# Gate inputs of a mixing layer in natural order, and another order of steps in the attention bodies

**Profile.** The page is one execution under the profiler, slowest core; times in us unless marked ns, Lnnn a source line. Parts: engine busy times, 40 slices in busy tenths (PEclk is TensorE's granted clock), DMA queues, the critical chain, the costliest instruction groups (busy, mean ns, idle before and its releaser), DMA issues.

```text
span 233.7 us, 6368 instructions
## 1 busy us (share of the span) xinstructions
PE 195.9 (84%) x2552; PEld 157.2 (67%) x2552; DVE 141.3 (60%) x647; ACT 97.0 (42%) x192; POOL 72.9 (31%) x77
## 2 busy tenths in 40 slices
PE   0268999979978984997896998979897868999994
PEld 0167887967758653886785876767676657646774
DVE  1576715642499679357576776859676788643001
ACT  2435597326350122251452434344443409438430
POOL 6050292000000014365554453645364515501000
PEclk9999999999997996599599999999999967999999
DMA  6639200000000000000000000000000000000112
GB/s 164 160 83 361 101 0 1 3 0 0 3 0 0 3 0 1 3 3 0 3 3 1 4 3 3 4 3 4 3 0 4 3 3 0 4 0 0 36 34 67
DMA packets 7183, 6.24 MB, mean 27 GB/s; under 512 B 4641, under 2 KB 6914, under 8 KB 7026
## 3 DMA queue, kind: packets, MB, share of 16 engines
q1 hardware_dynamic: 5586, 4.57, 6.8%
q10 hardware_dynamic: 1344, 0.77, 1.4%
q0 software_dynamic: 224, 0.49, 0.7%
HBM read 5.05 MB, written 0.79 MB: 25 GB/s over the span
## 4 chain that ended last, share of the span: by engine, by line
PE 63%; DVE 20%; ACT 6%; issue 5%; DMA 3%; SPq 1%; DVEq 0%; ACTq 0%
PE bank L907 7%; DVE shown L1229 7%; PE pair L879 6%; PE bank L894 5%; PE bank L997 5%; PE bank L1007 5%; PE bank L641 4%; PE bank L923 4%; DMA x<-in_x 3%; PE bank L735 3%; DVE qm L1241 2%; DVE den L1250 2%; PE bank L706 2%; PE pair L735 2%; ACT vaug L605 2%
## 5 line engine op out<-in xcount | busy, mean ns | idle before, releaser
L419 POOL TENSOR_TENSOR shown<-shown,nm 128x512 f32<-128x512 f32 x48 | 49.8, 1042 | 108.4 <-DVE nm L1229 108.0
L1229 DVE CUSTOM_DVE_ANT_0 shown<-bank,bias_sb 128x128 f32<-128x128 f32 x192 | 43.7, 285 | 25.2 <-PE bank L907 12.8
L567 ACT ACTIVATE prob<-bank 128x512 f32<-128x512 f32 x48 | 28.5, 596 | 58.9 <-PE bank L907 58.9
L907 PE MATMUL bank<-cst,shown 128*128 128x128 f32 x192 | 34.0, 304 | 1.2 <-POOL shown L419 1.2
L907 PEld LDWEIGHTS bank<-cst,shown 128*128 128x128 f32 x192 | 23.5, 154 | 4.3 <-POOL shown L419 1.6
L894 PE MATMUL bank<-kc,qm 32*128 32x128 f32 x384 | 20.8, 305 | 4.4 <-DVE nm L1229 3.9
L923 PE MATMUL bank<-prob,vaug 128*32 128x32 f32 (+1 forms) x1152 | 22.8, 217 | 0.6 <-ACT prob L567 0.6
L923 PEld LDWEIGHTS bank<-prob,vaug 128*32 128x32 f32 x1152 | 16.1, 118 | 10.1 <-issue 5.1
L894 PEld LDWEIGHTS bank<-kc,qm 32*128 32x128 f32 x384 | 17.7, 206 | 6.0 <-DVE nm L1229 4.3
L1250 DVE RECIPROCAL den<-pair 128x128 f32<-128x128 f32 x16 | 15.3, 954 | 7.0 <-PE pair L938 7.0
L879 PE MATMUL pair<-wval_sb,xT 97*128 97x96 f32 x96 | 13.7, 297 | 3.6 <-DVE x_sb L1259 2.7
(11 more groups left out here) (141 smaller groups left out, 329.9 us busy)
## 6 DMA issues: line engine op xcount, KB each, us to landing
bias_sb<-in_bias SPq DMA_DIRECT2D x1, 1536.0 KB, 9.0
x<-in_x SPq DMA_DIRECT2D x4, 192.0 KB, 5.1
x_sb<-in_x SPq DMA_DIRECT2D x4, 192.0 KB, 4.4
out<-x SPq DMA_DIRECT2D x4, 192.0 KB, 2.1
vaug<-in_lw ACTq DMA_DIRECT2D x1, 384.0 KB, 6.1
w_sb<-in_w POOLq DMA_DIRECT2D x2, 144.0 KB, 5.8
vaug<-in_ow ACTq DMA_DIRECT2D x1, 192.0 KB, 7.0
ob_sb<-in_obs SPq DMA_DIRECT2D x1, 192.0 KB, 8.0
```

The costliest lines, as they stand in the source:

```text
L419: nc.gpsimd.tensor_tensor(shown[u % 3][:, :, :], shown[u % 3][:, :, :], nm[u % 3][:, :].unsqueeze(2).to_broadcast([P, HALF, P]), ALU.subtr ...
L567: act.activation(prob[u % 3][:, :, :, :].rearrange("p h i q -> p (h i q)"), p_t[u % 2][:, :], ACT.Exp).then_inc(p_done, 1)
L907: mm = pe.transpose(p_t[u % 2][:, h * P:(h + 1) * P], shown[u % 3][:, h, :], ident)
L1229: last = nc.vector.tensor_tensor_reduce(shown[u % 3][:, h, :], p_s[u % 3][:, h * P:(h + 1) * P], bias_sb[:, g, f * HALF + h, :], 1.0, LEAS ...
```

**Old kernel.**

| what | value |
|---|---|
| measured, median of 3 | 235.64 us |
| the profiled execution, its time | 235.49 us |
| its span | 233.7 us |
| mean granted TensorE clock | 0.941 |
| TensorE busy | 195.9 us (84%) |
| VectorE busy | 141.3 us (60%) |
| ScalarE busy | 97.0 us (42%) |
| GpSimd busy | 72.9 us (31%) |
| one strip of `biased` (L1229; four make a unit) | 285 ns, x192 |
| one reciprocal of the denominators (L1250) | 954 ns, x16 |
| one filler matmul of keep_clock (L641) | 597 ns, x24; each call issues two |

**Task.**

```python
# layer 0: x is (8, 16, 16, 96); D1 = 192
xn = srms(x)
u = silu(xn @ Wu + bu)
v = silu(xn @ Wv + bv).reshape(b, H, W, NH, HD).transpose(0, 3, 1, 2, 4)
out = tno_apply(v, a_h, -3) + tno_apply(v, a_w, -2)   # Toeplitz mixing along rows and columns
x = (u * out) @ Wo + bo + x                           # u * out is the gate
# layer 1: neighbourhood attention, 12 heads of 8, window 7x7
h = neighborhood_attention(layer_norm(x, ln1_g, ln1_b), w_qkv, b_qkv, rpb, w_proj, b_proj, 12, 7)
x = x + h
y = layer_norm(x, ln2_g, ln2_b)
x = x + gelu(y @ w1 + b1) @ w2 + b2
```

**Patch.** wsum and u_sb are laid out in natural order (image, row, column). ScalarE evacuates gates and back transposes through a view that writes them so, VectorE's adds go through the matching view, and the gates become plain slices. In all bodies the order on TensorE becomes turned(1), project_v, attend(0), turned(2), sums(1), and output(1) comes behind attend(2); VectorE takes biased(5) ahead of divided(1). In the first bodies the value projection of image 0 and its evacuation move behind the first scores, fillers are added, and VectorE's statistics, inverse roots and normed of the layer norm move.

```diff
@@ -298,20 +298,18 @@
         def added_view(t, i):
 
             if i < 4:
-                return t[:, 0:A_COLS].rearrange("c (u h b) -> c h u b", u=W, h=H)[:, 4 * i:4 * i + 4]
-            return t[:, A_COLS:].rearrange("c (u h b) -> c h u b", u=W, h=B_ROWS)[:, 4 * (i - 4):4 * (i - 4) + 4]
-
-        def pair_view(t, blk, c):
-
-            if blk == 0:
-                return t[:, 0:A_COLS].rearrange("c (u h b) -> c b h u", u=W, h=H)[:, 2 * c:2 * c + 2]
-            return t[:, A_COLS:].rearrange("c (u h b) -> c b h u", u=W, h=B_ROWS)[:, 2 * c:2 * c + 2]
-
-        def pair_natural(t, blk, c):
-
-            if blk == 0:
-                return t[:, 0:A_COLS].rearrange("c (b h u) -> c b h u", b=B, h=H)[:, 2 * c:2 * c + 2]
-            return t[:, A_COLS:].rearrange("c (b h u) -> c b h u", b=B, h=B_ROWS)[:, 2 * c:2 * c + 2]
+                return t[:, 0:A_COLS].rearrange("c (b h u) -> c h u b", b=B, h=H)[:, 4 * i:4 * i + 4]
+            return t[:, A_COLS:].rearrange("c (b h u) -> c h u b", b=B, h=B_ROWS)[:, 4 * (i - 4):4 * (i - 4) + 4]
+
+        def column_view(t, k):
+
+            if k < 4:
+                return t[:, 0:A_COLS].rearrange("c (b h u) -> c u h b", b=B, h=H)[:, 4 * k:4 * k + 4]
+            return t[:, A_COLS:].rearrange("c (b h u) -> c u h b", b=B, h=B_ROWS)[:, 8 * (k - 4):8 * (k - 4) + 8]
+
+        def columns_psum(t, k):
+
+            return t.rearrange("p (u h b) -> p u h b", u=4 if k < 4 else 8, b=B)
 
         def rpe_col(net, j):
             return vec[:, V_RPE + V_NET * net + j:V_RPE + V_NET * net + j + 1]
@@ -355,7 +353,9 @@
 
         def gate(eng, blk, c):
 
-            return eng.tensor_tensor(pair_natural(gated, blk, c), pair_view(wsum, blk, c), pair_view(u_sb, blk, c), ALU.mult)
+            n = (A_COLS, A_COLS // 2)[blk] // CHUNKS
+            cols = slice(A_COLS * blk + n * c, A_COLS * blk + n * c + n)
+            return eng.tensor_tensor(gated[:, cols], wsum[:, cols], u_sb[:, cols], ALU.mult)
 
         block = ctx.enter_context(nc.Block())
 
@@ -480,7 +480,7 @@
 
                 act.wait_ge(s_u, k + 1)
                 col = V_BU + (k > 3)
-                act.activation(u_sb[:, k * 512:(k + 1) * 512], ring_bank("gates", k)[:, :], ACT.Silu,
+                act.activation(column_view(u_sb, k), columns_psum(ring_bank("gates", k)[:, :], k), ACT.Silu,
                                bias=vec[:, col:col + 1]).then_inc(s_ue, 1)
 
             def turned_out(j):
@@ -525,7 +525,7 @@
             def back_out(k):
 
                 act.wait_ge(s_back, BACK_ORDER.index(k) + 1)
-                act.activation(wsum[:, k * 512:(k + 1) * 512], back_bank[BACK_ORDER.index(k) % 4][:, :], ACT.Copy).then_inc(s_wsum, 1)
+                act.activation(column_view(wsum, k), columns_psum(back_bank[BACK_ORDER.index(k) % 4][:, :], k), ACT.Copy).then_inc(s_wsum, 1)
 
             for m in (0, 2, 4):
                 conv_out(m)
@@ -573,6 +573,20 @@
                         wait(act, on_done, 2 * bo + f - 1)
                         act.activation(weighted[:, f * P:(f + 1) * P], p_o[f], ACT.Copy).then_inc(weighted_done, 1)
 
+                def values(b, k):
+
+                    if b is None:
+                        return
+                    act.wait_ge(v_ready, b + 1)
+                    if is_turn(b, 0) or is_turn(b, 1):
+                        act.wait_ge(s_init, 2 * b + 2)
+                    wait(act, pv_done, UNITS * (b - 1))
+                    for g in range(GROUPS):
+                        last = act.activation(
+                            vaug[k][:, :, HG * g:HG * g + HG, HD * g:HD * g + HD],
+                            p_v[:, :, HG * HD * g:HG * HD * (g + 1)].rearrange("p j (n d) -> p j n d", n=HG), ACT.Copy)
+                    last.then_inc(v_done, 1)
+
                 def keys():
 
                     if bp is not None:
@@ -581,6 +595,9 @@
                         act.activation(kc[p][:, :], p_qk[0:C, IMG:2 * IMG], ACT.Copy).then_inc(k_done, 1)
 
                 weigh(0)
+                if is_turn(bs, 0):
+                    root(1, CHUNKS, CHUNKS)
+                    values(bs, 1 - p)
                 if is_turn(bp, 3) or is_turn(bp, 4):
                     gained(bp - 1, s_lt, V_LN1G, V_LN1B, s_lte)
                 exp(bo, 4)
@@ -596,20 +613,10 @@
                 exp(bs, 1)
                 if is_turn(bs, B - 1):
                     root(0, CHUNKS - 1, 2 * CHUNKS - 1)
-                if bp is not None:
-                    act.wait_ge(v_ready, bp + 1)
-                    if is_turn(bp, 0) or is_turn(bp, 1):
-                        act.wait_ge(s_init, 2 * bp + 2)
-                    wait(act, pv_done, UNITS * (bp - 1))
-                    for g in range(GROUPS):
-                        last = act.activation(
-                            vaug[p][:, :, HG * g:HG * g + HG, HD * g:HD * g + HD],
-                            p_v[:, :, HG * HD * g:HG * HD * (g + 1)].rearrange("p j (n d) -> p j n d", n=HG), ACT.Copy)
-                    last.then_inc(v_done, 1)
+                if not is_turn(bp, 0):
+                    values(bp, p)
                 exp(bs, 2)
                 exp(bs, 3)
-                if is_turn(bp, 0):
-                    root(1, CHUNKS, CHUNKS)
                 if is_turn(bp, 1):
                     gained(1, s_lt, V_LN1G, V_LN1B, s_lte)
 
@@ -869,14 +876,14 @@
                                        xT[:, bp * IMG:(bp + 1) * IMG], start=True, stop=True)
                     mm.then_inc(qk_ready, 1)
 
-                def project_v():
-                    if bp is None:
+                def project_v(b):
+                    if b is None:
                         return
-                    pe.wait_ge(q_done, bp + 1)
+                    pe.wait_ge(q_done, b + 1)
                     if bo is not None:
                         pe.wait_ge(x2_done, 2 * bo + 1)
                     for j, r0 in enumerate(WINDOWS):
-                        mm = pe.matmul(p_v[:, j, 0:C], xT[:, bp * IMG + r0 * W:bp * IMG + r0 * W + P], wval_sb[0:C + 1, :],
+                        mm = pe.matmul(p_v[:, j, 0:C], xT[:, b * IMG + r0 * W:b * IMG + r0 * W + P], wval_sb[0:C + 1, :],
                                        start=True, stop=True)
                     mm.then_inc(v_ready, 1)
 
@@ -947,6 +954,8 @@
 
                 ln2 = is_turn(bo, B - 1)
                 scores(0)
+                if is_turn(bs, 0):
+                    project_v(bs)
                 if is_turn(bp, 3) or is_turn(bp, 4):
                     pe.wait_ge(v_done, bp)
                     transposes(bp - 1, V_LN1G, s_lt, s_lte, s_ln)
@@ -961,6 +970,8 @@
                 project()
                 if is_turn(bp, 0):
                     keep_clock(3)
+                if is_turn(bs, 0):
+                    keep_clock(2, p_t[1])
                 attend(bo, 4, p)
                 if ln2:
                     for c in range(1, CHUNKS - 1):
@@ -968,14 +979,17 @@
                 turned(bs, 0)
                 output(0)
                 attend(bo, 5, p)
+                if is_turn(bs, 0):
+                    keep_clock(2, p_t[1])
                 scores(1)
+                turned(bs, 1)
                 if ln2:
                     keep_clock(1)
-                project_v()
-                turned(bs, 1)
+                if not is_turn(bp, 0):
+                    project_v(bp)
                 attend(bs, 0, 1 - p)
+                turned(bs, 2)
                 sums(1)
-                turned(bs, 2)
                 attend(bs, 1, 1 - p)
                 turned(bs, 3)
                 if is_turn(bp, 1):
@@ -983,8 +997,8 @@
                     transposes(1, V_LN1G, s_lt, s_lte, s_ln)
                 if ln2:
                     keep_clock(3)
+                attend(bs, 2, 1 - p)
                 output(1)
-                attend(bs, 2, 1 - p)
 
             images(body)
 
@@ -1216,6 +1230,7 @@
             summed_up(3)
             dve.wait_ge(s_x1, CHUNKS)
             statistics(1, x1)
+            statistics(2, x1)
 
             def body(bp, bs, bo, p):
                 def biased(u):
@@ -1262,17 +1277,15 @@
                     dve.wait_ge(s_bias, 16)
                 ln2 = is_turn(bs, B - 1)
                 biased(0)
-                if is_turn(bp, 1):
-                    inverse_roots(1, CHUNKS, 2)
                 biased(1)
                 divided(0)
                 if ln2:
                     statistics(0, x_sb)
                     statistics(1, x_sb)
                 biased(2)
+                queries()
                 if is_turn(bp, 1):
-                    normed(1, x1, s_ln)
-                queries()
+                    inverse_roots(1, CHUNKS, 2)
                 if is_turn(bp, 2) or is_turn(bp, 3):
                     normed(bp, x1, s_ln)
                 if is_turn(bo, 0) or is_turn(bo, 1):
@@ -1281,14 +1294,15 @@
                 if ln2:
                     statistics(2, x_sb)
                 if is_turn(bp, 0):
-                    statistics(2, x1)
```

(4 more changed lines are left out.)

**Forecast.** TensorE was taken to bound the attention, with waits in each body. Terms of 5 + 3.5 + 2 = 10.5 us, of which 9.5 kept, gave 235.6 - 9.5 = 226.1 us, range 222.5 to 230.

**Effect.** New time over old: 0.9497, so faster.

The changed kernel took 224.58 us (median of four executions, 222.23 to 224.64) against 235.42 us before (235.12 to 237.52). The ratio is 0.9497, with a 95% interval of 0.9414 to 0.9580: faster by 5%. Its profiled execution took 224.53 us, with a span of 222.7 us and a mean granted clock of 0.981 (before 235.49 us, 233.7 us and 0.941). The executions of one kernel differ by 2 us and more, with their granted clock, so a ratio counts only those within 1.5% of the fastest of their kernel, which leaves three of fifteen (231.60 to 234.95 us) of the kernel before in the last two experiments, and leaves out one execution of an experiment that was disturbed throughout (615.43 us).

The account below looks back on a forecast made before the run.

Parts of the forecast that it names:

- The settled bodies: General attention bodies: most of TensorE's 1.07 us idle ahead of sums(1) goes, part comes back; 0.75 us in each of seven, 5 us.
- The reason given for them: Attention bodies: unit 1's exponential runs beside project_v, and unit 2's transpose beside ScalarE's evacuation of the value projection.
- The first bodies: Start of attention: scores(0) no longer behind project_v (1.31 us), queries no longer behind normed (1.82 us); 3.5 us in all.
- Its charge for fillers: First bodies: two projections fall into one body and keep_clock adds about 3.4 us of filler, so 3.5 us won, not 6.
- The layout: Mixing layer: contiguous gates save about 0.7 us each, strided adds rise to about 1.1 us; 2 us won.
- The forecast named this: Mixing layer: TensorE's shorter wait before mix_second may spare part of a half-clock stretch; no separate size given.
- The sum: Whole kernel: 5 + 3.5 + 2 = 10.5 us won, of which 9.5 kept, giving 226.1 us.
- That discount: Whole kernel: of 10.5 us only 9.5 kept, as waits rarely vanish whole.
- the tail: End of the kernel: nothing expected.
- The way to the other side: ScalarE's twelve strided writes and VectorE's six adds each cost 0.5 us more, output(1) returns the bodies' gain; about 240 us.

Follow-up runs that it names:

- the last two experiments: The kernel before with only the layout changed, ratio 0.9958; and the changed kernel without its two new groups of fillers, 222.38 us, ratio 0.9530.

**Why the prediction was right, and where a term was off.**

The forecast was 226.1 us within 222.5 to 230; measured were 224.58 us. The main cause of the gain is the order of the steps in the general attention bodies: with that order alone in the kernel before, the time fell from 236.78 to 229.92 us, a ratio of 0.9728 (0.9658 to 0.9798), and the span by 6.2 us, more than half of the whole.

- **The settled bodies, forecast 0.75 us each, seven times, 5 us (5.25 by the product).** Right in a settled body: 12.84 us became 12.10 us. TensorE's waits for the value evacuation (6.2 us in all) vanished and waits for the division (4.2 us in all) appeared, as the forecast had it; in one body 1.07 us went and 0.61 us came. The forecast left out a wait of 0.21 us for VectorE's residual ahead of the value projection, which went too. The term was still low: the bodies that end at the scores of images 2 to 7 won 6.3 us, of which those up to images 2 and 3 won 2.4 and 1.1 us. The one before image 2 ran at a granted clock of 0.80 before and 1.00 after, also with the settled order alone, and how much of its 2.4 us is clock and how much order was not taken apart. The forecast counted every body as a settled one.
- **The reason given for them, an exponential hidden beside project_v and an evacuation hidden beside a transpose.** Right, and too narrow. With project_v put back ahead of the transpose of unit 1 in the changed kernel, bodies took 12.45 to 12.80 us and the kernel 228.06 us; the chain there ran through VectorE, whose biased(4) waited for that transpose to free its buffer. With sums(1) put back ahead of the transpose of unit 2, a body took 13.00 us and the kernel 229.19 us. So either move undone takes back most or all of a body's gain: VectorE's last units and the division must start early, because they end the body. The later places of output(1) and of biased(5) were not tried one by one.
- **The first bodies, forecast 3.5 us.** Measured 3.1 us: 1.30 us up to the first scores, which no longer stand behind a projection of 1.31 us, and 16.00 - 14.24 = 1.76 us in the body behind them, against the kernel with the settled order alone. That body ran at a granted clock of 0.68 there and 1.00 in the changed kernel, and its second value projection took 2.69 us there and 1.31 us here, as the forecast expected. Its charge for fillers was right in kind: with the two new groups (3.4 us of TensorE) taken out of the changed kernel, the body took 12.46 us, so they cost 1.8 us of the span, and the later bodies kept full clock without them. The moves in these bodies were not tried apart from each other or in the kernel before.
- **The layout, forecast 2 us.** Measured 2.7 us in its stage, 18.78 to 16.09 us; the four other traces with the new layout have 16.08 to 16.10 us there. For the kernel's time this is supported, not shown, since with the layout alone in the kernel before the ratio was 0.9958 (0.9864 to 1.0052). Large gates took 0.69 us (forecast 0.7) and adds 1.05 us (forecast 1.1). TensorE's wait ahead of the second mixing matmuls shrank by 1.0 us. The other 1.7 us came behind it: from 71.2 us on TensorE ran at a granted clock of 0.73 before, and in the changed kernel at 1.00 from 72.1 us on, after the shorter wait. The kernel with only the order of the bodies changed, which has the old layout, has a granted clock of 0.91 at 62 to 80 us as the one before has, and all five with the new layout have 1.00. The forecast named this and undersized it.
- **The sum.** In the two traces the three terms measure 6.28 + 3.06 + 2.69 = 12.0 us, where the forecast added 10.5 and then kept 9.5 "as waits rarely vanish whole". That discount was the term that was off: no stage behind the mixing got longer. Another 0.5 us was won in the first scored body by the settled order, and 0.5 us in the tail, for which the forecast had nothing; the tail took 49.9 to 52.7 us in the seven traces, so no cause is shown for that. Of these 13.0 us the profiled spans show only 11.0 us, because the trace of the changed kernel holds a stretch of half clock in unchanged work, worth 1.95 us. Whether its other executions held it too is not known; the quickest took 222.23 us. That the forecast came within 1.5 us of the measured 224.58 us is thus in part luck: terms that were too small, and a stretch that nobody counted.
- **The way to the other side, 240 us, with slow strided writes and adds on the path and the later division taking the bodies' gain back.** ScalarE's strided writes did get slower by 0.46 us each, and VectorE's adds by 0.32 us. Most of them ran in idle time. On the path stand a Copy and a Silu of ScalarE, 1.04 and 1.15 us, where a product of TensorE and one Silu, 1.07 and 0.69 us, stood before, so the first gate started only 0.45 us later, measured from the last paired product. Two adds stand between the gates; even so the way from the first gate to the second mixing matmuls fell from 6.44 to 4.96 us. The wait for the division took back 0.61 us of the 1.28 us of waits that went in a settled body.

On the strides, the Trainium skill, page "SBUF — State Buffer", section "Door 1: The DMA port swizzle", states that an access pays a penalty each time that it moves to another 16-byte line. The traces agree: reading both inputs 512 bytes apart cost 1249 against 687 ns for 512 columns, and adds with runs of eight floats, as in the old layout, took 734 ns against 1052 ns where each float lies 512 or 1024 bytes from the next.

**What to carry to other kernels.**

Where two engines hand units around in a ring, ask what each transpose or matmul releases (a buffer, a bank, a unit of another engine) and put those that release the engine which ends the body ahead of long work that releases nothing soon; judge such moves together: here either of two, undone, took back most of a body's gain. A strided access belongs on the engine and at the time that has slack: here it moved from the gates, where it stood on the path, to evacuations of which most waited anyway. Test each filler that is meant to hold the clock by taking it out.

**What the runs showed of the hardware that was not expected.**

- ScalarE pays for strided float writes as VectorE does for strided reads: 595 to 1050 ns for a Copy and 687 to 1151 ns for a Silu of 128x512, so about 0.9 ns more per column, when neighbouring columns are written 512 bytes or more apart.
- A half-clock stretch can fall into work that is the same in every run: in the changed kernel 50 to 56 us had a granted clock of 0.72, while TensorE was busy all the time. Waits of 0.92 and 0.65 us for VectorE stand just ahead of it, but the six other traces of normal executions have the same two waits and full clock behind them, so these runs do not show what set it off. It cost 1.95 us against the kernel before. That kernel ran once in 231.60 us, at a mean clock of 0.970, against 234.5 to 237.6 us at 0.93 to 0.95, so differences of 1% between kernels of this kind need the trace beside the times.
- TensorE can be slow while the record of its clock shows nothing. One execution, of the changed kernel with the old layout, took 615.43 us at a recorded granted clock of 1.000: a filler matmul of 128x512 took 1926 ns in place of 597 ns, while a strip of VectorE took 287 ns, as ever (285 ns). The cause is not known.
